# The iterative inverse of a Nyström attention: the last two groups of heads step in two halves of two heads

### Which function is being tuned?

```python
def _iterative_inv(mat, n_iter=6):
    I = jnp.eye(mat.shape[-1], dtype=mat.dtype)
    K = mat
    V = K.swapaxes(-1, -2) / jnp.max(jnp.sum(K, axis=-2))
    for _ in range(n_iter):
        KV = jnp.matmul(K, V)
        V = jnp.matmul(0.25 * V, 13.0 * I - jnp.matmul(KV, 15.0 * I - jnp.matmul(KV, 7.0 * I - KV)))
    return V
...
X = jnp.matmul(jnp.matmul(kernel_1, _iterative_inv(kernel_2)), jnp.matmul(kernel_3, V))
```

### What was edited?

For groups 6 and 7 (`HALVED = 6`) each of the products, the copy W2, the difference D, the tile F and the next state is made in two instructions (or two sets of two matmuls), heads 0 and 1 first and then heads 2 and 3, which are the two PSUM banks of the lane. The semaphores count two for a group's step instead of one where halves are used: for groups 0 to 5 the single instruction adds 2, a half adds 1, and `done_by` gives the count to wait for. The last next state, which writes `Gaug`, stays whole. The matrix products themselves and the order of the ticks are the same.

```diff
+HALVED = 6
+halves = lambda g: ((0, GH),) if g < HALVED else ((0, 2), (2, GH))
+done_by = lambda n, hi: 2 * n - (GH - hi) // 2
...
             def first_product(g, it):
                 l = g % LANES
                 if it == 0:
                     pe.wait_ge(S["w_ready"], g + 1)
-                else:
-                    pe.wait_ge(S["wn_ready"], wn_count(g, it))
-                for j in range(GH):
-                    r = mm(head_ps(l, j, 0, WA), Wl[l][:, j, 0:P], Wl[l][:, j, :], start=True, stop=True)
-                r.then_inc(S["mm1_ps"], 1)
+                for lo, hi in halves(g):
+                    if it:
+                        pe.wait_ge(S["wn_ready"], done_by(wn_count(g, it), hi))
+                    for j in range(lo, hi):
+                        r = mm(head_ps(l, j, 0, WA), Wl[l][:, j, 0:P], Wl[l][:, j, :], start=True, stop=True)
+                    r.then_inc(S["mm1_ps"], (hi - lo) // 2)
...
             def second_product(g, it):
                 l = g % LANES
-                pe.wait_ge(S["d_ready"], first_count(g, it))
                 at, w = (0, WA) if it < ITERS - 1 else (P, HD)
-                for j in range(GH):
-                    r = mm(head_ps(l, j, at, w), W2l[l][:, j, 0:P], Dl[l][:, j, at:at + w], start=True, stop=True)
-                r.then_inc(S["mm2_ps"], 1)
+                for lo, hi in halves(g):
+                    pe.wait_ge(S["d_ready"], done_by(first_count(g, it), hi))
+                    for j in range(lo, hi):
+                        r = mm(head_ps(l, j, at, w), W2l[l][:, j, 0:P], Dl[l][:, j, at:at + w], start=True, stop=True)
+                    r.then_inc(S["mm2_ps"], (hi - lo) // 2)
...
             def difference(g, it):
                 l = g % LANES
                 at = 0 if it < ITERS - 1 else P
-                dve.wait_ge(S["w2_ready"], first_count(g, it))
-                v.scalar_tensor_tensor(out=Dl[l][:, :, at:WA], in0=lane_ps[l][:, :, at:WA], scalar=-1.0 / (7 * scale_of(it)),
-                                       in1=Wl[l][:, :, at:WA], op0=ALU.mult, op1=ALU.add).then_inc(S["d_ready"], 1)
+                for lo, hi in halves(g):
+                    dve.wait_ge(S["w2_ready"], done_by(first_count(g, it), hi))
+                    v.scalar_tensor_tensor(out=Dl[l][:, lo:hi, at:WA], in0=lane_ps[l][:, lo:hi, at:WA],
+                                           scalar=-1.0 / (7 * scale_of(it)), in1=Wl[l][:, lo:hi, at:WA],
+                                           op0=ALU.mult, op1=ALU.add).then_inc(S["d_ready"], (hi - lo) // 2)
...
-                dve.wait_ge(S["f_ready"], first_count(g, it))
-                dve.wait_ge(S["mm2_ps"], second_count(g, it))
...
-                v.scalar_tensor_tensor(out=Gaug[:, g % 4, :, 0:HD] if last else Wl[l], in0=lane_ps[l][:, :, at:WA],
-                                       scalar=7.0 / (15 * scale_of(it)), in1=Fl[l][:, :, at:WA], op0=ALU.mult,
-                                       op1=ALU.add).then_inc(S["gaug_ready" if last else "wn_ready"], 1)
+                for lo, hi in ((0, GH),) if last else halves(g):
+                    dve.wait_ge(S["f_ready"], done_by(first_count(g, it), hi))
+                    dve.wait_ge(S["mm2_ps"], done_by(second_count(g, it), hi))
+                    v.scalar_tensor_tensor(out=Gaug[:, g % 4, :, 0:HD] if last else Wl[l][:, lo:hi, :],
+                                           in0=lane_ps[l][:, lo:hi, at:WA], scalar=7.0 / (15 * scale_of(it)),
+                                           in1=Fl[l][:, lo:hi, at:WA], op0=ALU.mult, op1=ALU.add
+                                           ).then_inc(S["gaug_ready" if last else "wn_ready"], 1 if last else (hi - lo) // 2)
...
             def square_state(g, it):
-                act.wait_ge(S["mm1_ps"], first_count(g, it))
-                f(W2l[g % LANES], lane_ps[g % LANES], ACT.Copy, scale=15.0 / (13 * scale_of(it))).then_inc(S["w2_ready"], 1)
+                for lo, hi in halves(g):
+                    act.wait_ge(S["mm1_ps"], done_by(first_count(g, it), hi))
+                    f(W2l[g % LANES][:, lo:hi, :], lane_ps[g % LANES][:, lo:hi, :], ACT.Copy,
+                      scale=15.0 / (13 * scale_of(it))).then_inc(S["w2_ready"], (hi - lo) // 2)
...
-                pool.wait_ge(S["w2_ready"], n + 1)
-                g_.tensor_tensor(Fl[l][:, :, at:WA], Wl[l][:, :, at:WA], W2l[l][:, :, at:WA], ALU.subtract).then_inc(S["f_ready"], 1)
+                for lo, hi in halves(g):
+                    pool.wait_ge(S["w2_ready"], done_by(n + 1, hi))
+                    g_.tensor_tensor(Fl[l][:, lo:hi, at:WA], Wl[l][:, lo:hi, at:WA], W2l[l][:, lo:hi, at:WA],
+                                     ALU.subtract).then_inc(S["f_ready"], (hi - lo) // 2)
```

### What did one profiled run look like?

How to read it: one execution, slowest core, us unless ns; L and a number is a source line. 1 busy time by engine, 2 the same in 40 slices (tenths; PEclk the granted TensorE clock), 3 DMA queues, 4 the chain that set the end, 5 groups by cost and what they waited for, 6 DMA issues and landing times.

```text
span 457.5 us, 7691 instructions
## 1 busy us (share of the span) xinstructions
PE 417.6 (91%) x2721; PEld 246.5 (54%) x2721; DVE 284.8 (62%) x654; ACT 240.9 (53%) x456; POOL 125.5 (27%) x149
## 2 busy tenths in 40 slices
PE   8999988999888988889889898999999999689996
PEld 6453222333232574365545447999799977563431
DVE  2878977877823454656677962665367445864773
ACT  1526666766677535735565665543554355533531
POOL 7462401112110110002453240664256325221000
PEclk9979999999799999999997999999999999988999
DMA  6562558000011000274064203000000000000000
GB/s 169 166 179 83 128 138 184 4 3 2 1 34 33 1 0 2 78 195 102 7 186 122 70 4 79 1 1 1 0 3 1 1 0 2 0 2 0 0 24 23
DMA packets 29483, 23.25 MB, mean 51 GB/s; under 512 B 14606, under 2 KB 26406, under 8 KB 29446
## 3 DMA queue, kind: packets, MB, share of 16 engines
q1 hardware_dynamic: 29446, 22.77, 19.1%
HBM read 17.29 MB, written 5.24 MB: 49 GB/s over the span
## 4 chain that ended last, share of the span: by engine, by line
PE 66%; DVE 13%; SPq 6%; ACT 6%; issue 5%; DMA 2%; POOL 0%; DVEq 0%; ACTq 0%; POOLq 0%
PE ps L1041 9%; PE ps L1049 8%; PE ps L581 5%; PE ps L571 4%; PE ps L716 3%; SPq L317 3%; PE ps L549 2%; SPq L362 2%; PE ps L1023 2%; PE ps L962 2%; PE ps L702 2%; DMA QS<-negT 2%; PE ps L996 2%; PE ps L896 2%; PE ps L606 2%
## 5 line engine op out<-in xcount | busy, mean ns | idle before, releaser
L1776 ACT ACTIVATE PT<-ps 128x512 f32<-128x512 f32 x128 | 70.2, 601 | 34.8 <-PE ps L571 34.4
L1177 DVE TENSOR_REDUCE negm<-ps 128x1 f32<-128x512 f32 x112 | 71.3, 683 | 16.8 <-PE ps L549 16.5
L2086 POOL TENSOR_TENSOR late<-late 128x544 f32<-128x544 f32 (+1 forms) x36 | 41.8, 1161 | 67.0 <-ACT late L1909 66.9
L1041 PE MATMUL ps<-late 128*128 128x136 f32 x384 | 53.1, 282 | 0.9 <-DVE late L1573 0.8
L571 PE MATMUL ps<-QS,KS 75*128 75x512 bf16 x128 | 48.5, 394 | 4.8 <-DMA QS<-negT 3.1
L1909 ACT ACTIVATE late<-ps 128x544 f32<-128x544 f32 x48 | 29.9, 623 | 41.9 <-PE ps L1041 41.9
L1041 PEld LDWEIGHTS ps<-late 128*128 128x128 f32 x384 | 48.4, 190 | 3.9 <-DVE late L1573 3.4
L549 PE MATMUL ps<-KS,QS 72*128 72x512 bf16 x112 | 44.2, 402 | 0.4 <-DVE negm L1177 0.2
L1562 DVE SCALAR_TENSOR_TENSOR late<-ps,late 128x544 f32<-128x544 f32 (+1 forms) x36 | 22.9, 636 | 31.1 <-ACT late L1909 30.8
L1049 PE MATMUL ps<-late 128*128 128x136 f32 (+1 forms) x288 | 39.2, 277 | 3.2 <-DVE late L1562 3.2
L1049 PEld LDWEIGHTS ps<-late 128*128 128x128 f32 x288 | 36.8, 190 | 6.3 <-DVE late L1562 4.9
(11 more groups left out here) (274 smaller groups left out, 754.3 us busy)
## 6 DMA issues: line engine op xcount, KB each, us to landing
QS<-parts_layer SPq DMA_DIRECT2D x24, 120.0 KB
KS<-parts_layer SPq DMA_DIRECT2D x24, 120.0 KB
QS<-parts_layer SPq DMA_DIRECT2D x24, 96.0 KB
KS<-parts_layer SPq DMA_DIRECT2D x24, 96.0 KB
parts_layer<-early SPq DMA_DIRECT2D x16, 128.0 KB, 1.8
parts_layer<-QS SPq DMA_DIRECT2D x8, 160.0 KB, 1.8
parts_layer<-early SPq DMA_DIRECT2D x8, 160.0 KB, 1.9
xT<-in_xT SPq DMA_DIRECT2D x2, 256.0 KB, 3.1
```

What stands on the lines that cost most here:

```text
L1041: r = mm(head_ps(l, j, 0, WA), Wl[l][:, j, 0:P], Wl[l][:, j, :], start=True, stop=True)
L1177: v.tensor_reduce(negm[:, g % 2, u:u + 1], bank(m % 3), AX.X, ALU.max, negate=True).then_inc(S["smax_done"], 1)
L1776: f(PT[:, k % 2 * 4 + n % GH, :], bank(3 + n % 3), ACT.Exp, scale=MAPS).then_inc(S["exp_done"], 1)
L2086: g_.tensor_tensor(Fl[l][:, :, at:WA], Wl[l][:, :, at:WA], W2l[l][:, :, at:WA], ALU.subtract).then_inc(S["f_ready"], 1)
```

### What were the times without the change?

| | before |
|---|---|
| time, median of 3 runs | 461.18 us (458.75 to 469.97) |
| profiled execution: its time, its span | 459.38 us, 457.5 us |
| TensorE matmul (PE) busy | 417.6 us, 91% |
| VectorE (DVE) busy | 284.8 us, 62% |
| ScalarE (ACT) busy | 240.9 us, 53% |
| GpSimd (POOL) busy | 125.5 us, 27% |
| first products of the inverse, line 1041 | 53.1 us |
| second products of the inverse, line 1049 | 39.2 us |
| chain that ended last, by engine | PE 66%, DVE 13%, SyncE's queue 6%, ACT 6% |

### What was predicted before the run?

TensorE, shared by two lanes, was taken to wait on ScalarE and VectorE; 1.5 us of removed waits against 1.5 us of added VectorE instructions gave about zero, and a lean of -0.7 us gave 460.5 us, range 456.5 to 464.5 us.

### What happened to the run time?

Change in run time: -1.1%.

The kernel after takes 453.68 us, the median of 6 runs (451.22 to 458.32), against 460.58 us before in 6 runs of the same comparison. The ratio is 0.9888, with a 95% interval of 0.9844 to 0.9932: faster by 1.1%, outside the range of 456.5 to 464.5 us. Medians are over all runs of a kernel; ratios, intervals, mean times and mean clocks leave out the runs that lie over 1.5% above their kernel's fastest, so a ratio can be nearer to 1 than the quotient of the medians.

A forecast was written before the change was run, and what follows sets the result against it.

The forecast's parts named there:

- the passage first product, copy, difference, second product: Groups 6 and 7 of the inverse: copy 0.62 us, difference 0.72 us, then TensorE idle 0.55 us; halves overlap two heads' work.
- the removable wait: TensorE's second products wait 3.2 us for the difference in the stretch; an estimated 1.5 us was counted as removable.
- waits that the modelled ends of matmuls hide: Waits on TensorE hidden by modelled ends were expected to shrink too, the reason for leaning to a 0.7 us gain.
- Two short waits: TensorE's wait of 0.55 us before a second product was to go, and so were the other short waits.
- The waits beside the norm: The longest wait, 1.0 us, while VectorE does norm and routing, such as 2.29 us of scaled copies, was to keep its length.
- the cost of the added instructions: VectorE gets 22 more instructions at about 0.14 us, 3.1 us; about 11 between 390 and 410 us cost 1.5 us.
- the prediction's own sum: Removable waits of -1.5 us plus 1.5 us of added VectorE instructions, about zero, then a lean to -0.7 us.

### Why was the prediction wrong?

The forecast was 460.5 us, about no change, with a range of 456.5 to 464.5 us; the change takes 453.68 us against 460.58 us, ratio 0.9888 (0.9844 to 0.9932), and beside the kernel before once more 0.9935 (0.9894 to 0.9977).

**The main cause** of what was measured is that the halves of the copy and the difference let TensorE begin the second product of two heads while ScalarE and VectorE are still at the other two. Between the start of group 6's squares and its mix (the stretch) the kernel takes 44.05 and 44.00 us in two profiles, against 46.17 us before, all but about 1 us of each at full clock. With only the way from the first to the second product in halves the kernel kept the gain (ratio 0.9927, interval 0.9886 to 0.9969); with none in halves the ratio was 1.0008 (0.9963 to 1.0053), with only the next state in halves 1.0091. With TensorE's products left whole and every other engine in halves it was 0.9983: the overlap needs TensorE's products in halves too. The stretch accounts for 2.1 us; the rest of the difference is under "Open" and "Missing".

**Right: which wait.** The prediction named the passage first product, copy, difference, second product as the place of the gain. From the second product the way back to the first leads over VectorE alone, a single 0.72 us. Halving only that moved the first part of the stretch, up to the product ahead of the norm, from 25.84 us (none in halves) to 25.64 us; halving only the way to the second product gave 23.79 us.

**Nearly right: the removable wait.** The prediction called 1.5 us removable, from 3.2 us of idle time ahead of the matmuls of the second products, and leaned on 0.7 us more for waits that the modelled ends of matmuls hide. Together that is 2.2 us, and the stretch shortened by 2.1 us after all added costs. The idle time ahead of those matmuls fell from 3.2 to 2.0 us; ahead of their weight loads, where it is not hidden, the share that ends with the difference fell from 4.9 to 2.9 us. Two short waits, 0.33 and 0.55 us, went, as it said. The waits beside the norm, which it took to stay, shrank: 0.54 and 0.96 us became 0.16 and 0.79 us. The one that stayed is the last, beside the routing: 0.79 us before, 1.01 us after. The longest wait before, and the same one after:

```profile
396.48 1.19 PE L1049 MATMUL ps<-late 128*128 128x136 f32 x8 [0.96 <-DVE late L1562]
```

```profile
392.02 1.19 PE L1058 MATMUL ps<-late 128*128 128x136 f32 x8 [0.79 <-DVE late L1572]
```

**Wrong, and the step that failed: the cost of the added instructions, which cancelled the gain.** The prediction took 0.14 us for each added VectorE instruction, from small ones of 0.17 us apiece, and laid 11 of them, 1.5 us, on the path to the mix. But the length of an instruction is not what it adds to a row of them: the difference of 0.72 us that starts at 402.35 us before ends 0.08 us after its successor has started, at 402.99 us. Two halves back to back take 0.78 or 0.79 us against 0.71 or 0.72 us for the whole: about 0.07 us apiece. The page Vector Engine (DVE) Microarchitecture Reference of the Trainium skill, section 5.2, gives about 75 ns of fixed cost per instruction after queue overlap, and the trace agrees (about 70 ns). Where the second half had to wait for ScalarE's the pair takes 0.91 us. Over the kernel the difference and next state together went from 59.2 to 61.3 us busy, 2.1 us for 22 instructions and not 3.1 us; and from the product before the norm to the mix, where the 1.5 us should have stood, the kernel after is 0.4 us shorter (20.32 against 20.77 us). At 0.07 us apiece the 11 cost 0.8 us, and the prediction's own sum gives 1.4 us faster instead of 0.7 us. That is still inside its range: this step explains why the sum missed the gain in the stretch, and not the whole way to 453.68 us.

**Missing: what the new counting costs.** The prediction had no term for it. A whole step now adds 2 to its semaphore. In the kernel with no group in halves, which differs from the kernel before in the counting alone, the difference starts 0.72 us after the copy instead of 0.66 us, and the first part of the stretch takes 25.84 us instead of 25.40 us. The halves themselves therefore win 2.1 us in that part (25.84 to 23.73 us), of which 1.7 us show against the kernel before.

**Missing: TensorE's clock.** The sum had no term for it. Beside the norm TensorE waits for VectorE. In the profile with nothing in halves it was busy for 2.71 of 5 us there, and then the granted clock fell to 1.2 GHz for 10.2 us, after which the stretch took 50.5 us instead of 46.2 us. In the profile of the kernel before it was busy for 2.66 of 5 us and the clock stayed at 2.4 GHz, so the drop is not certain even where TensorE idles. Filling that idle time with spare products raised the mean granted clock of the runs from 0.973 to 0.980; with only the next state in halves it was 0.963 against 0.972, at 462.78 us the slowest time of all. The page TensorE: Matmul & The Clock Gate of the Trainium skill says in its Part 1 that the default state is the slow one and activity releases it; the run with the spare products agrees with the second half of that, and no run here shows the default. For the change itself, beside the kernel before once more: time times mean clock went from 445.7 to 443.8 us, 1.9 us with a standard error of 0.7 us, against the stretch's 2.1 us, while the mean time of the same runs fell by 3.2 us (458.2 to 455.0 us). The remaining 1.3 us go with a mean clock higher by 0.0027. That share fits, but the standard error of the clocks' difference is 0.0024, so it is argued and not shown.

**Open.** The ratio of the first comparison stands for 5 us (0.9888), that of the second for 3 us (0.9935); the intervals overlap. Of the 4.9 us between the first two profiles 2.4 us arose ahead of the first instruction in halves, where DMA waits and the length of two clock drops differed between the executions. Over all 23 and 12 runs of the second comparison the mean clock is 0.965 before and 0.974 after, so the clock's share may be larger than 1.3 us; that is not shown either, nor why the mean clock was lowest with only the next state in halves. How often the kernel before has the drop near 394 us can't be said from one profile of it.

### What carries over to other kernels?

When two chains take turns on one engine, add up the way through the others from an end to the next start; where it is longer than the work that the other chain offers (here 0.6 us of copy and 0.7 us of difference against one product of 0.9 us), halves by PSUM bank were worth making, while on the way back, over VectorE alone, they won 0.2 us of 25.8 us. Size an added instruction by what two halves in a row take beyond the whole (0.79 against 0.72 us), not by the length of a small one, and read TensorE's waits at the weight loads. Give a control that changes only the bookkeeping its own run: here it cost 0.4 us in a stretch of 25 us. And where TensorE idles, count its clock: the same order of instructions took 46.2 or 50.5 us.

### What did the hardware show?

One and the same order of instructions ran a 46 us stretch in 46.2 us or in 50.5 us, mostly by a clock drop of 10.2 us in it (0.4 us of it came with the counting of the semaphores), and the kernel before spread from 453.28 to 462.76 us over 35 runs on one chip. The fixed cost of a VectorE instruction behind another was about 0.07 us, half of the 0.14 us that small ones of 0.17 us suggest; ScalarE's, from the pair of 0.69 us that follows a whole product against 0.62 us, was 0.07 us too, and not 0.2 us. A step that adds 2 to a semaphore instead of 1 let the waiting VectorE start 0.07 us later: 0.72 or 0.73 us after the start of the copy in 28 of 29 handovers, against 0.65 or 0.66 us in 30 of 30.
